# The aggregate's bias term moved from TensorE to VectorE in the second node update of a graph network

**Profile.** The page is one execution under the profiler, slowest core; times in us unless marked ns, Lnnn a source line. Parts: engine busy times, 40 slices in busy tenths (PEclk is TensorE's granted clock), DMA queues, the critical chain, the costliest instruction groups (busy, mean ns, idle before and its releaser), DMA issues. The chain is left out here.

```text
span 2179.2 us, 28047 instructions
## 1 busy us (share of the span) xinstructions
PE 1918.9 (88%) x5916; PEld 976.5 (45%) x5917; DVE 1071.5 (49%) x2331; ACT 688.3 (32%) x1176; POOL 1090.4 (50%) x1133
## 2 busy tenths in 40 slices
PE   2888899999887999698999999999969998399992
PEld 2333333333474666444333333333335656266661
DVE  4332323232350000295888888888854565344344
ACT  3343333333451222142333333333321221122220
POOL 3777777777431000253776767676721566512221
PEclk9666655555677999898999999999989999699996
DMA  5333333333434666198888888888866762122215
GB/s 159 102 103 102 102 103 101 101 101 102 158 119 163 255 258 251 57 342 283 248 246 244 245 243 245 245 245 245 244 179 182 157 168 43 42 64 64 63 58 191
DMA packets 185760, 360.86 MB, mean 166 GB/s; under 512 B 38603, under 2 KB 96287, under 8 KB 185303
## 3 DMA queue, kind: packets, MB, share of 16 engines
q0 software_dynamic: 63488, 188.31, 28.8%
q1 hardware_dynamic: 119976, 168.89, 25.2%
q10 hardware_dynamic: 2223, 2.87, 0.5%
HBM read 257.00 MB, written 76.74 MB: 153 GB/s over the span
## 5 line engine op out<-in xcount | busy, mean ns | idle before, releaser
L555 PE MATMUL banks<-SCR 128*128 128x257 f32 x832 | 474.2, 677 | 60.1 <-ACT SCR L515 45.5
L1130 POOL DMA_INDIRECT SCR<-src_proj,src_items x416 | 400.3, 962 | 195.5 <-issue 87.2
L502 POOL DMA_INDIRECT SCR<-h_rows,src_items x416 | 408.6, 982 | 159.4 <-ACT SCR L515 71.0
L1219 PE MATMUL banks<-SCR 128*128 128x512 f32 x832 | 387.2, 608 | 4.5 <-DVE SCR L1180 3.9
L555 PEld LDWEIGHTS banks<-SCR 128*128 128x128 f32 x832 | 197.4, 294 | 336.4 <-ACT SCR L515 335.6
L1164 ACT ACTIVATE SCR<-SCR 128x1024 f32<-128x1024 f32 x208 | 220.0, 1058 | 361.6 <-DVE SCR L1193 361.6
L515 ACT ACTIVATE SCR<-SCR,w_items 128x256 f32<-128x256 f32 x416 | 211.2, 509 | 321.3 <-DMA SCR<-h_rows,src_items 312.1
L541 DVE TENSOR_TENSOR BIG<-BIG,banks 64x257 f32 x208 | 87.5, 421 | 355.3 <-PE banks L555 352.1
L1193 DVE TENSOR_TENSOR SCR<-SCR,banks 128x1024 f32<-128x1024 f32 x208 | 253.8, 1220 | 14.8 <-issue 5.7
L1219 PEld LDWEIGHTS banks<-SCR 128*128 128x128 f32 x832 | 150.4, 191 | 239.1 <-issue 157.8
L1230 PE MATMUL banks<-SCR,zeros 128*64 128x512 f32 x832 | 201.4, 605 | 0.0
(11 more groups left out here) (287 smaller groups left out, 2076.3 us busy)
## 6 DMA issues: line engine op xcount, KB each, us to landing
expert_in<-zeros SPq DMA_DIRECT2D x61, 512.0 KB, 11.1
BIG<-in_L_ffn_w SPq DMA_DIRECT2D x16, 1024.0 KB, 7.9
SCR<-in_attr_t SPq DMA_DIRECT2D x104, 128.0 KB, 3.4
SCR<-dst_proj SPq DMA_DIRECT2D x104, 128.0 KB, 4.4
BIG<-zeros SPq DMA_DIRECT2D x25, 512.0 KB, 4.0
XTRA<-BIG SPq DMA_DIRECT2D x92, 128.0 KB, 4.8
BIG<-in_L_ffn_W SPq DMA_DIRECT2D x16, 512.0 KB
SCR<-expert_in SPq DMA_DIRECT2D x56, 128.0 KB, 2.0
```

Of the source, the lines that this page charges most:

```text
L502: nc.gpsimd.indirect_dma_start(out=rows0[:, n % R0, :], out_offset=None, in_=H0, in_offset=bass.IndirectOffsetOnAxis(ap=src_items[:, n:n + ...
L555: mm = nc.tensor.matmul(BANKS[slot][:, 0:257], S0[:, slot, t * P:(t + 1) * P], msg0[:, (slot * TPG + t) % NMSG, :], start=t == 0, stop=t = ...
L1130: nc.gpsimd.indirect_dma_start(out=f_rows[:, n % R1, :], out_offset=None, in_=PROJ, in_offset=bass.IndirectOffsetOnAxis(ap=src_items[:, n: ...
L1219: mm = nc.tensor.matmul(BANKS[t], f_cat[:, slot, t * P:(t + 1) * P], f_rhs[:, slot, :], start=True, stop=True)
```

**Starting point.**

| quantity | value |
|---|---|
| median of 3 runs | 2182.61 us (2182.01 to 2184.66) |
| profiled execution | 2180.93 us, span 2179.2 us |
| TensorE matmul busy, span | 1918.9 us, 88% |
| VectorE busy, span | 1071.5 us, 49% |
| ScalarE busy, span | 688.3 us, 32% |
| L1625, hidden products | 256 records, busy 94.0 us, 5.1 us idle before them, 4.4 behind ScalarE L1703 |
| L1203, VectorE scalar_tensor_tensor, 128x512, one operand in PSUM | 208, mean 746 ns |
| 1752 to 1784 us (a full group) | TensorE busy 30.90 of 32.00, VectorE 17.89, ScalarE 7.14, clock 1.00 |
| 1816 to 1848 us (groups of two) | TensorE busy 24.38 of 32.00, VectorE 19.39, ScalarE 6.17, clock 0.84 |

**Reference program.**

```python
def _L1_gnn_ref(h, edge_index, edge_attr, eW1, eb1, eW2, eb2, nW1, nb1, nW2, nb2, ln_gamma, ln_beta):
    m = relu([h[src], h[dst], edge_attr] @ eW1 + eb1) @ eW2 + eb2
    agg = segment_sum(m, dst)
    h_upd = relu([h, agg] @ nW1 + nb1) @ nW2 + nb2
    return layer_norm(h + h_upd, ln_gamma, ln_beta)
...
x = x + _L1_gnn_ref(_layernorm(x), ...)
x = x + _L1_ffn_ref(_layernorm(x), ...)   # logits = xn @ Wr + br; top 2 of 8 experts
```

**Change tried.** The bias products and the diagonals go. The counts are stored to DRAM in an earlier phase and come back as rows broadcast over the partitions (`degrees`), with the bias as a column (`eb2_col`). VectorE reads the aggregate out of PSUM as `degrees * eb2 + bank` in place of ScalarE's copy. TensorE issues the halves of the first two hidden products that read the node rows before it waits for that read. The router's products come one step later, and VectorE takes two output tiles instead of one ahead of the one-hot chain.

```diff
@@ earlier phase, sync
                 sp.wait_ge(c_cnt, 1)
+                sp.dma_start(COUNTS.rearrange("(t p) -> p t", p=P), CNT[:], allow_slow_non_contiguous=True).then_inc(c_saved, 16)
@@ update1, sync
+                def degrees_of(g):
+                    if g > 1:
+                        sp.wait_ge(v_gt, 2 * g - 2)
+                    t, k = TILES[g][0], len(TILES[g])
+                    sp.dma_start(degrees[g % 2][:, 0:k * P], COUNTS[t * P:(t + k) * P].partition_broadcast(P)).then_inc(n_in[g % 2], 16)
...
                         if k == 1:
                             transposed_rows(g - 1)
+                            degrees_of(g)
                         sums_b(m)
@@ tensor
                     pe.wait_ge(s_at, end_of(g))
-                    pe.wait_ge(v_diag, g + 1)
...
                         for c in range(4):
-                            nc.tensor.matmul(BANKS[i][:, 0:w], eW2s[:, c, i * P:(i + 1) * P], AT[:, c, 0:w], start=c == 0, stop=False)
-                        nc.tensor.matmul(BANKS[i][:, 0:w], eb2s[:, i * P:(i + 1) * P], diags[g % 2][:, 0:w], start=False, stop=True).then_inc(g_agg, 1)
+                            m = nc.tensor.matmul(BANKS[i][:, 0:w], eW2s[:, c, i * P:(i + 1) * P], AT[:, c, 0:w], start=c == 0, stop=c == 3)
+                        m.then_inc(g_agg, 1)
...
-                    pe.wait_ge(s_gt, 2 * g + 2)
                     pe.wait_ge(ht_in, 16 * end_of(g))
+                    def hidden(f, cs):
+                        for c in cs:
+                            m = nc.tensor.matmul(BANKS[2 + f % 2][:, 0:w], nW1s[:, c, f * P:(f + 1) * P], (HT if c < 2 else GT)[:, c % 2, 0:w],
+                                                 start=c == 0, stop=c == 3)
+                        return m
+                    def router(s):
+                        if s == 1 and g == 1:
+                            pe.wait_ge(r_w, 112)
+                        if s == 2 and g > 1:
+                            pe.wait_ge(v_lg, g - 1)
+                        if 2 <= s < len(behind) + 2:
+                            logits(behind[s - 2], s - 2)
+                        if 1 <= s < len(behind) + 1:
+                            turn_rows(behind[s - 1])
+                    hidden(0, (0, 1))
+                    hidden(1, (0, 1))
+                    pe.wait_ge(v_gt, 2 * g + 2)
                     for f in range(4):
                         if 4 * g + f >= 2:
                             pe.wait_ge(s_relu, 4 * g + f - 1)
-                        for c in range(4):
-                            m = nc.tensor.matmul(...)
-                        m.then_inc(g_hid, 1)
+                        hidden(f, (2, 3) if f < 2 else range(4)).then_inc(g_hid, 1)
                         if f < len(ahead):
                             turn_sums(ahead[f], g + 1)
-                        if f == 0 and g == 1:
-                            pe.wait_ge(r_w, 112)
-                        if f == 1 and g > 1:
-                            pe.wait_ge(v_lg, g - 1)
-                        if 0 < f <= len(behind):
-                            logits(behind[f - 1], f - 1)
-                        if f < len(behind):
-                            turn_rows(behind[f])
+                        router(f)
...
                         m.then_inc(g_out, 1)
-                        if k == 0 and len(behind) == 4:
-                            logits(behind[3], 3)
+                        if k < 2:
+                            router(4 + k)
@@ scalar
-                    for i in range(2):
-                        if g and i == 0:
-                            deviations(g - 1)
-                            act.wait_ge(g_hid, 4 * g)
-                        act.wait_ge(g_agg, 2 * g + (i + 1))
-                        nc.scalar.activation(GT[:, i, 0:w], BANKS[i][:, 0:w], ACT.Copy).then_inc(s_gt, 1)
                     if g:
+                        deviations(g - 1)
                         deviations2(g - 1)
...
-                        if f < len(behind):
-                            read_rows(behind[f])
+                        if 1 <= f < len(behind) + 1:
+                            read_rows(behind[f - 1])
+                    if len(behind) == 4:
+                        read_rows(behind[3])
@@ vector
-                def diagonal(g):
-                    ...
+                def read_agg(g, i):
+                    w = len(TILES[g]) * P
+                    if i == 0:
+                        dve.wait_ge(n_in[g % 2], 16 * (g // 2 + 1))
+                        if g:
+                            dve.wait_ge(g_hid, 4 * g)
+                    dve.wait_ge(g_agg, 2 * g + (i + 1))
+                    nc.vector.scalar_tensor_tensor(GT[:, i, 0:w], degrees[g % 2][:, 0:w], eb2s[:, i:i + 1], BANKS[i][:, 0:w], ALU.mult, ALU.add).then_inc(v_gt, 1)
...
                 def updated(g):
                     e_invert(g)
-                    for step in (f_centre, lambda n: g_update(n, g), h_stats, i_aggregate):
+                    for n in TILES[g]:
+                        f_centre(n)
+                    if g < LAST:
+                        read_agg(g + 1, 1)
+                    for step in (lambda n: g_update(n, g), h_stats, i_aggregate):
...
-                for n in TILES[1]:
+                fold(1)
+                dve.wait_ge(u_w, 32)
+                read_agg(0, 0)
+                read_agg(0, 1)
+                for n in TILES[1][1:]:
                     fold(n)
...
-                    outputs(g, (0,))
+                    outputs(g, range(len(tiles))[:2])
                     if g:
                         read_logits(g - 1)
                         members(g - 1)
-                    outputs(g, range(1, len(tiles)))
+                    outputs(g, range(len(tiles))[2:])
                     if g:
                         positions(g - 1)
+                    if g < LAST:
+                        read_agg(g + 1, 0)
                     updated(g)
...
-                    if g + 2 <= LAST:
-                        diagonal(g + 2)
```

More of the change, by code:

```diff
@@ L101, in build @@
         HTD = dram("h1_transposed", (NPAD, D))
+        COUNTS = dram("in_degrees", (NPAD,))
         BUF1 = dram("expert_in1", (ROWS1 + 2 * P, D))
@@ L762, in build @@
         XS = 6
-        c_again = phase_sem("c_again")
+        c_again, c_saved = phase_sem("c_again"), phase_sem("c_counts_saved")
         def project_sync(sp):
@@ L780, in landed @@
                 sp.sem_inc(e_landed, 1)
+            sp.wait_ge(c_saved, 16)
             sp.wait_ge(d_y, NS * E + 2 * NS + 1)
@@ L1252, in build @@
         HS = [SCR[:, 6144 + k * D:6144 + (k + 1) * D] for k in range(4)]
-        diags = [SCR[:, 7168 + k * GW:7168 + (k + 1) * GW] for k in range(2)]
+        degrees = [SCR[:, 7168 + k * GW:7168 + (k + 1) * GW] for k in range(2)]
         eW2s = SCR[:, 8192:9216].rearrange("p (c n) -> p c n", n=D)
@@ L1256, in build @@
         nW1s = SCR2[:, 0:2048].rearrange("p (c n) -> p c n", n=DM)
-        eb2s = SCR2[:, 2048:2048 + D]
+        eb2s = SCR2[:, 2048:2050]
         xnT = SCR2[:, 2304:2304 + D].rearrange("p (c n) -> p c n", c=2)
@@ L1289, in build @@
             "sumsT", "agg", "hidden", "out", "rowsT", "logits", "ranks"))
[L1290 to L1293, removed]
+        s_at, s_relu, s_std1, s_std2, s_xt = (phase_sem("u_" + n) for n in (
+            "sumsT_read", "relu", "std1", "std2", "rowsT_read"))
+        (v_fold, v_gt, v_h, v_y, v_st1, v_mv1, v_rs1, v_t1, v_x, v_st2, v_mv2, v_rs2, v_t2, v_xn) = (phase_sem("u_" + n) for n in (
+            "folded", "agg_read", "h", "y", "y_stats", "y_aggr", "y_rstd", "y_centred", "x", "x_stats", "x_aggr", "x_rstd", "x_centred", "rows"))
         v_lg, v_mem, v_pos, v_st, v_tab = (phase_sem("u_" + n) for n in ("logits_read", "members", "positions", "route_steps", "table_steps"))
@@ L1299, in build @@
         p_nb, p_bet = phase_sem("u_nb2_added"), phase_sem("u_beta_added")
+        n_in = [phase_sem(f"u_degrees_in{k}") for k in range(2)]
         q_done = [phase_sem(f"u_scattered{k}") for k in range(len(XN))]
@@ L1544, in _ @@
                 transposed_rows(0)
+                degrees_of(0)
                 sums_a(1)
@@ L1550, in _ @@
                 sums_a(3)
+                degrees_of(1)
                 rows_of(nb2s, "L1_gnn_nb2", r_w)
@@ L1623, in _ @@
                             pe.wait_ge(s_relu, 4 * g + f - 1)
-                        for c in range(4):
-                            m = nc.tensor.matmul(BANKS[2 + f % 2][:, 0:w], nW1s[:, c, f * P:(f + 1) * P], (HT if c < 2 else GT)[:, c % 2, 0:w],
-                                                 start=c == 0, stop=c == 3)
-                        m.then_inc(g_hid, 1)
+                        hidden(f, (2, 3) if f < 2 else range(4)).then_inc(g_hid, 1)
                         if f < len(ahead):
                             turn_sums(ahead[f], g + 1)
-                        if f == 0 and g == 1:
-                            pe.wait_ge(r_w, 112)
```

(17 more changed lines are left out.)

**After the run.** The kernel now needs 0.84% more time.

The changed kernel takes 2203.31 us (median of 4 runs, 2197.9 to 2207.81) against 2183.05 us for the one before in the same comparison: ratio 1.0084, 95% interval 1.0067 to 1.0102, so it is slower by 15 to 22 us. Its profiled execution took 2197.9 us, span 2196.2 us; the one of the kernel before took 2180.93 us, so the traces show a difference of 17.0 us where the medians differ by 20.3.

What follows compares the result with a forecast made beforehand. A ring through TensorE and VectorE was taken to bound the second node update; -2.6, +2.8 and +3.0 gave about +3 us per full group, 13 for four, 3 for the small ones: 2197 us, range 2179 to 2209.

Steps and rivals of the forecast that it cites:

- the two waits that grew: On TensorE: ranking products wait for VectorE's one-hot chain, and transposes of the next sums wait for VectorE's folds.
- the sum: Per full group -2.6, +2.8 and +3.0, so about +3 us; four full groups give 13, the small ones 3.
- The clock: In the second node update, a slightly lower clock was called possible, with no size.
- The removed bias products and the wait for ScalarE's copy: On TensorE, both bias products and the wait behind them go: 2.6 us per full group, 3 us more from three small groups.
- The later chain: The one-hot chain starts behind the second output tile, adding about 2.8 us in the open before the ranking products.
- The first fold: On VectorE, the first fold of the next sums comes 2.4 us later against the ranking products.
- the second fold: On VectorE, starts 5.9 us after the first, its one buffer being filled in between; new TensorE wait of about 3 us.
- The small groups: In the sum over the second node update, the small groups lose 3 us.
- The way in which the kernel was to end not slower: Folds ahead of TensorE, chain hidden behind output products: 2167 us; chances faster 0.2, within 0.2% 0.15.

**Why the prediction was right, and which of its sizes were off.**

The forecast had the direction right, the time inside its range, and it named the two waits that grew. One step failed, and part of the sum came out by luck.

The main cause of the loss is the wait of TensorE for VectorE's one-hot chain, on which the ranking products of the top-2 choice depend. The change put that chain behind the second output tile, so that its first instruction came 5.50 us after the first output product instead of 2.95, and TensorE's idle time ahead of the ranking products grew from 0.41 to 2.33 us in every full group. With that part of the change alone, and the bias left on TensorE, the kernel was slower by 0.65% (0.40 to 0.91%), and no full group waited for a fold; the whole change was slower by 0.84% (0.67 to 1.02%). With the whole change but the chain back in its old place no difference from before shows (ratio 1.0006, 0.9990 to 1.0023).

The second cause, which shows in the time only together with the first, is that the folds of the next sums are late: VectorE adds the two halves of the next group's sums, and TensorE waits to transpose the result. With the folds moved earlier in VectorE's order the kernel took 2187.88 us (ratio to before 1.0026) where the whole change took 2203.31. With the ranking products moved behind 3.4 us of aggregate products it took 2190.53 (1.0034). With both moves it took 2181.49 (0.9988, 0.9975 to 1.0000). The single savings, 15.4 and 12.8 us, add up to more than the loss of 20.3, so inside the whole change the two waits weigh about alike and are not independent. The clock is one way in which they meet: three of the four full groups ran below 1.00 after the whole change, one of four with either move, none with both.

The steps of the prediction, one by one:

- The removed bias products and the wait for ScalarE's copy were put at 2.6 us per full group. Both did go: the hidden products follow the aggregate with no idle time, and TensorE has four records fewer. What could be collected was less. With VectorE's reads and the old chain, undisturbed full groups took 34.3 and 33.9 us instead of 35.6 and 35.1, so 1.3 and 1.2 us won, because TensorE then waited 1.20 us for VectorE's rows.
- The later chain was put at 2.8 us, with its start before at 1.9 us after the first output product. That is where VectorE first read the output; the chain itself began at 2.95 us, which changes nothing in the sum. From the first output product to the ranking products it was 10.47 us (1780.68 to 1791.15) against 7.93 before: 2.5 us, of which 1.9 show as idle time.
- The first fold was put 2.4 us later against the ranking products. In the two groups that began at full clock it came 11.5 us behind them (1710.15 to 1721.61) instead of 9.0, so that step was right. In the other two it came 13.2 us behind (1753.13 to 1766.29), since VectorE's read waited for slower aggregate products.
- **The step that failed in its mechanism** is the second fold. It was to start 5.9 us after the first one starts, "since its one buffer is filled in between", and that gave a new wait of about 3 us. It started 4.0 to 4.2 us after the first, held by the router's rows ahead of it in VectorE's order and not by the transfer, and the wait was 1.3 us in three groups and 1.5 in the fourth. The 5.9 us in the trace before held 1.83 us of waiting for that transfer, which is not a constant of the kernel.
- The sum took the four full groups as alike, and one stood out. In the one from 1710.15 us on, the last two folds waited 4.63 and 5.95 us for their sums to be loaded, TensorE waited 1.51 and 3.12 us for folds, and the interval grew by 7.4 us instead of 2.4 to 2.7. The same two folds waited 3.07 and 3.02 us in the kernel before, where TensorE had no wait for them. Why the loads were later is open: weights of the last stage were being loaded then, but also in the group ahead of it, where the waits were 2.90 and 3.01 us.

```profile
1733.24 0.69 DVE L1788 TENSOR_TENSOR XTRA<-XTRA 128x512 f32<-128x512 f32 x1 [4.63 <-DMA XTRA<-BIG]
1739.88 0.69 DVE L1788 TENSOR_TENSOR XTRA<-XTRA 128x512 f32<-128x512 f32 x1 [5.95 <-DMA XTRA<-BIG]
```

- The clock was named as "possible" and given no size. It is worth 1.7 us in the group from 1753.13 us on, sixteen aggregate records in 8.81 us against 7.11, and more in the one before it, where eight hidden records took 5.70 us against 3.60 and TensorE was busy for 36.01 us against 32.93 in the first full group, which ran at 1.00.
- The small groups were put at 3 us of loss, with no terms for it, right after 3 us of gain in them had been named; the last three intervals grew by 3.2. That they agree is luck.
- The first of the five four-tile groups was left out of the sum without a reason. It lost time too: from the first turned sums to the ranking products it was 53.9 us against 52.1, with a new wait of 1.92 us for its node rows and one of 1.85 us for the chain. These ranking products start at the same time (1671.94 us against 1671.91) because the stretch began 1.8 us earlier in this execution; the cause of that is open.

For the full group from 1753.13 us on the balance of measured rows is: bias products -1.7, wait for ScalarE -0.85, wait for the chain +1.9, wait for the fold +1.3, clock +1.7, together +2.35 us; the interval grew from 35.58 to 38.02, +2.44. The prediction had +3 with other terms. (In the first full group the clock gave nothing, but there were two waits for folds, 1.27 and 1.67 us.) Four full groups were put at 13 us and gave 14.9. So the sum came out near because an oversized fold wait stood in for the clock and for the disturbed group, and that too is luck. The forecast of 2197 us, 16 us on top of the profiled 2180.93, was 6 us short of 2203.31, inside its range.

The way in which the kernel was to end not slower (folds ahead of TensorE, chain hidden) was built: with both moved it was at most 0.25% faster, not 2167 us. Three full groups gained 1.5 to 2.1 us each. About 4 us went ahead of the full groups, where TensorE waited 5.66 us for the first four-tile group's node rows, and the groups of two did not gain anything either. What makes the node rows late is open; the new load of the counts was in every kernel that had this wait, and was never left out alone.

**What to carry to other kernels.**

When work is taken off the busiest engine, list which other engines' results it waits for next: the relieved engine arrives earlier at each of them, and here a gain of 2.6 us per group met a chain moved 2.5 us later and a fold 2.5 us later. A chain of fifteen to twenty tiny dependent instructions is best started as early as its input allows, and its consumer issued behind independent work. If a wait cannot be avoided, count also the slower products behind it: here they cost 1.6 to 3.1 us in three of four groups and nothing in the other, next to a wait that had grown by 1.9.

**What the runs showed of the hardware.**

Idle time of 2.3 us did not always lower TensorE's clock. With the later chain alone, each of four intervals had 2.32 us of it in one piece; the clock was 0.96 in one and 1.00 in the others. With the whole change, where 1.3 to 3.1 us of waiting for folds came on top, it was 0.92, 0.96 and 0.95 in three of the four, and 1.00 in the first, which had as many waits (2.33, 1.27 and 1.67 us).

Nor does it take the wait for the chain. With the ranking products moved, no such wait was left in the interval of 39.4 us, which had waits of 0.68, 1.83 and 2.34 us for folds, and its clock was 0.96. So in these traces the clock fell only in full groups with waits beyond the 0.4 and 0.7 us of the kernel before, and more often where there were more of them, but equal waits had unequal results, and no run tells which group will be slow. The Trainium skill says in "TensorE: Matmul & The Clock Gate", section "What's actually happening", that the gate follows how busy TensorE has recently been; the traces agree in that much.
